# Recommendation tower: the first tile's table loads, broadcasts and splits rearranged

## The edit

Broadcasts 0 to 2 of the ids go out from ScalarE's queue instead of SyncE's, the first of them ahead of the row numbers and the unit matrix. Each table is moved by one DMA with a run of 4 KB per partition instead of two with runs of 1 KB; W2 and the dense W1 come by one DMA each as well. The first two tables are put into `rows[1]`, the gather buffer of the second half tile, so that five tables can be on their way; GpSimd waits for two low parts before it gathers into that buffer. The ids of the second half come after the first two tables. ScalarE copies each raw table into two PSUM banks (those of the products or of the layers, in turn) after it has rounded it, and VectorE subtracts the rounded table from that copy, in two halves of 512 columns. VectorE makes the first two low parts between the halves of the first one-hot.

```diff
-        staged = [staging[:, 0:STAGE], staging[:, STAGE:2 * STAGE], work[:, at[1]:at[1] + STAGE]]
+        places = [staging[:, 0:STAGE], staging[:, STAGE:2 * STAGE], work[:, at[1]:at[1] + STAGE]]
+        def staged(n):
+            if n < FIRST_PLACES:            # FIRST_PLACES = 2
+                v = STAGE // P
+                return rows[1][:, n * v:(n + 1) * v, :].rearrange("p v d -> p (v d)")
+            return places[n % STAGES]
...
+        def raw_banks(l):
+            if l % 2 == 0:
+                return [bank[:].rearrange("p q j -> p (q j)") for bank in ps_g]
+            return [bank[:] for bank in ps_h]
...
             def place_free(n):
-                if n >= STAGES:
+                if n >= FIRST_PLACES + STAGES:
                     sp.wait_ge(lo_made, n - STAGES + 1)
-            for u in range(SUBS):
-                sp.dma_start(idx[:, 0, u], by_place[:, 0, u]).then_inc(first_ids_in[u], 16)
-            load_spread(0)
+            sp.dma_start(idx[:, 0, 0], by_place[:, 0, 0]).then_inc(first_ids_in[0], 16)
             for l in range(NL):
                 place_free(l)
-                to = staged[l % STAGES].rearrange("p (a b x) -> p a b x", b=2, x=2 * P)
-                frm = small_tables[:, l].rearrange("p (a b e) d -> p a b (e d)", b=2, e=2)
-                for half in range(2):
-                    sp.dma_start(to[:, :, half, :], frm[:, :, half, :]).then_inc(staged_in[l % STAGES], 16)
-                if l in (2, 3, 5, 7):
-                    load_spread((l + 1) // 2)
+                sp.dma_start(staged(l).rearrange("p (c d) -> p c d", c=CHUNKS), small_tables[:, l]
+                             ).then_inc(item_in(l), 16)
+                if l == 1:
+                    sp.dma_start(idx[:, 0, 1], by_place[:, 0, 1]).then_inc(first_ids_in[1], 16)
+                if l in (5, 7):
+                    load_spread(sp, (l + 1) // 2)
...
                     pool.wait_ge(first_ids_in[n], 16)
+                    if n == 1:
+                        pool.wait_ge(lo_made, FIRST_PLACES)
...
             def round_table(l):
-                round_item(l, table_hi[:, l].rearrange("p c d -> p (c d)"), staged[l % STAGES])
+                raw = staged(l)
+                round_item(l, table_hi[:, l].rearrange("p c d -> p (c d)"), raw)
+                if l >= 2:
+                    act.wait_ge(lo_made, l - 1)
+                for h, bank in enumerate(raw_banks(l)):
+                    nc.scalar.copy(bank, raw[:, h * STAGE // 2:(h + 1) * STAGE // 2]).then_inc(raw_copied, 1)
...
+            load_spread(act, 0)
+            act.dma_start(rown_sb[:], row_numbers).then_inc(rown_in, 16)
+            load_spread(act, 1)
+            load_spread(act, 2)
             act.dma_start(eye_sb[:], eye).then_inc(eye_in, 16)
-            act.dma_start(rown_sb[:], row_numbers).then_inc(rown_in, 16)
...
             def split_table(l):
-                split_item(l, table_lo[:, l].rearrange("p c d -> p (c d)"), staged[l % STAGES],
-                           table_hi[:, l].rearrange("p c d -> p (c d)"))
+                dve.wait_ge(hi_made, l + 1)
+                dve.wait_ge(raw_copied, 2 * l + 2)
+                hi = table_hi[:, l].rearrange("p c d -> p (c d)").bitcast(F32)
+                lo = table_lo[:, l].rearrange("p c d -> p (c d)")
+                for h, bank in enumerate(raw_banks(l)):
+                    part = slice(h * STAGE // 2, (h + 1) * STAGE // 2)
+                    last = nc.vector.tensor_tensor(lo[:, part], bank, hi[:, part], ALU.subtract)
+                last.then_inc(lo_made, 1)
...
-            make_onehots(0, 0)
-            for l in range(4):
-                split_table(l)
+            make_onehots(0, 0, range(0, 2))
+            split_table(0)
+            split_table(1)
+            make_onehots(0, 0, range(2, UNITS))
+            split_table(2)
+            split_table(3)
             make_onehots(0, 1)
```

More of the change, by code:

```diff
@@ L65 @@
 STAGES = 3
+FIRST_PLACES = 2
 STAGE = CHUNKS * P
@@ L200, in build_dlrm_tower @@
         small_in = sem("small_in")
+        first_staged_in = [sem(f"first_staged_in{n}") for n in range(FIRST_PLACES)]
         staged_in = [sem(f"staged_in{n}") for n in range(STAGES)]
@@ L203, in build_dlrm_tower @@
         summed = sem("summed")
+        raw_copied = sem("raw_copied")
         hi_made = sem("hi_made")
@@ L253, in regroup_back, with load_spread, item_in, wait_item @@
                                 back[n, 0:r]).then_inc(regrouped, 16)
+        def load_spread(queue, n):
+            t, pair = divmod(n, LB)
+            if n >= SPREADS:
+                queue.wait_ge(onehot_made, (n - SPREADS + 1) * UNITS)
+            queue.dma_start(spread_place(n), looked_ids[2 * pair:2 * pair + 2, t * TILE:(t + 1) * TILE]
+                         .partition_broadcast(P)).then_inc(spread_in[n % SPREADS], 16)
+        def item_in(n):
+            return first_staged_in[n] if n < FIRST_PLACES else staged_in[n % STAGES]
+        def wait_item(engine, n):
+            engine.wait_ge(item_in(n), 16 if n < FIRST_PLACES else ((n - FIRST_PLACES) // STAGES + 1) * 16)
+        def raw_banks(l):
+            if l % 2 == 0:
+                return [bank[:].rearrange("p q j -> p (q j)") for bank in ps_g]
+            return [bank[:] for bank in ps_h]
         block = ctx.enter_context(nc.Block())
@@ L260, in _ @@
         def _(sp):
[L261 to L267, removed]
             def load_x(t):
@@ L278, in place_free @@
             def place_free(n):
-                if n >= STAGES:
+                if n >= FIRST_PLACES + STAGES:
                     sp.wait_ge(lo_made, n - STAGES + 1)
-            for u in range(SUBS):
-                sp.dma_start(idx[:, 0, u], by_place[:, 0, u]).then_inc(first_ids_in[u], 16)
-            load_spread(0)
+            sp.dma_start(idx[:, 0, 0], by_place[:, 0, 0]).then_inc(first_ids_in[0], 16)
             for l in range(NL):
                 place_free(l)
-                to = staged[l % STAGES].rearrange("p (a b x) -> p a b x", b=2, x=2 * P)
-                frm = small_tables[:, l].rearrange("p (a b e) d -> p a b (e d)", b=2, e=2)
-                for half in range(2):
-                    sp.dma_start(to[:, :, half, :], frm[:, :, half, :]).then_inc(staged_in[l % STAGES], 16)
-                if l in (2, 3, 5, 7):
-                    load_spread((l + 1) // 2)
+                sp.dma_start(staged(l).rearrange("p (c d) -> p c d", c=CHUNKS), small_tables[:, l]
[4 more added lines that the diff above has]
+                    load_spread(sp, (l + 1) // 2)
             place_free(W2)
-            for k in range(0, M1, 2):
-                sp.dma_start(staged[W2 % STAGES].rearrange("p (k n) -> p k n", k=M1)[:, k:k + 2],
-                             w2.rearrange("(k p) n -> p k n", p=P)[:, k:k + 2]).then_inc(staged_in[W2 % STAGES], 16)
+            sp.dma_start(staged(W2).rearrange("p (k n) -> p k n", k=M1), w2.rearrange("(k p) n -> p k n", p=P)
+                         ).then_inc(item_in(W2), 16)
             place_free(WD)
-            for h in range(2):
-                sp.dma_start(staged[WD % STAGES].rearrange("p (h n) -> p h n", h=2)[:, h], w1_dense[:, h]
-                             ).then_inc(staged_in[WD % STAGES], 16)
+            sp.dma_start(staged(WD).rearrange("p (h n) -> p h n", h=2), w1_dense).then_inc(item_in(WD), 16)
             sp.wait_ge(lo_made, W2 + 1)
-            load_spread(LB)
-            load_spread(LB + 1)
+            load_spread(sp, LB)
+            load_spread(sp, LB + 1)
             for n, r in enumerate(ROWS):
@@ L310, in _ @@
                 if t == 1:
-                    load_spread(now + 2)
-                    load_spread(now + 3)
+                    load_spread(sp, now + 2)
+                    load_spread(sp, now + 3)
                 regroup_out(sp, t - 1)
-                load_spread(now + 4)
+                load_spread(sp, now + 4)
                 regroup_back(sp, t - 1, range(len(ROWS)))
@@ L319, in _ @@
                     for pair in range(3):
-                        load_spread(now + LB + pair)
+                        load_spread(sp, now + LB + pair)
                     load_x(t + 1)
-                    load_spread(now + LB + 3)
+                    load_spread(sp, now + LB + 3)
             t = tiles - 1
@@ L595, in round_item @@
             def round_item(n, to, frm):
-                act.wait_ge(staged_in[n % STAGES], (n // STAGES + 1) * 32)
+                wait_item(act, n)
                 nc.scalar.copy(to, frm).then_inc(hi_made, 1)
             def round_table(l):
-                round_item(l, table_hi[:, l].rearrange("p c d -> p (c d)"), staged[l % STAGES])
+                raw = staged(l)
[4 more added lines that the diff above has]
+                    nc.scalar.copy(bank, raw[:, h * STAGE // 2:(h + 1) * STAGE // 2]).then_inc(raw_copied, 1)
             def load_x(t):
                 act.dma_start(x[:, t, :], dense[:, t * TILE:(t + 1) * TILE]).then_inc(x_in[t], 16)
```

(15 more changed lines are left out.)

## What the kernel has to compute

```python
e = stack([tbl_f[ids[:, f]] for f in range(26)], axis=1)    # 2048 x 26 x 128, tables of 1000 to 125000 rows
sd = einsum('bfd,bd->bf', e, x)                             # x: dense features, 2048 x 128
ss = einsum('bfd,bgd->bfg', e, e)
z  = concat([x, sd, ss[:, iu, ju]], axis=1)                 # the upper triangle, 325 pairs
h  = relu(concat([z, x], axis=1) @ W1 + b1)                 # 607 -> 512
h  = relu(h @ W2 + b2)                                      # 512 -> 256
y  = h @ W3                                                 # 2048 x 1
```

## Where the time went without the edit

| | |
|---|---|
| median of the timed runs | 390.24 us |
| profiled execution, its own time | 387.64 us |
| its span | 385.8 us |
| TensorE matmul busy | 334.4 us (87%) |
| GpSimd busy | 270.0 us (70%), and 0.30 us between any two gathers |
| VectorE busy | 216.7 us (56%) |
| ScalarE busy | 113.2 us (29%) |
| DMA engines, 10 to 30 us | 95 to 97% busy, 257 and 283 GB/s |
| TensorE's granted clock, mean | 0.942 of full speed |

### Its profile

One profiled execution on the slowest core, in us unless ns is written; L12 is line 12 of the kernel. 1 busy time (PEld: TensorE's weight loads), 2 busy tenths in 40 slices (PEclk: granted clock), 3 DMA queues, 4 the chain that ended last, 5 costly groups with the idle time before them and its releaser, 6 DMA issues.

```text
span 385.8 us, 13901 instructions
## 1 busy us (share of the span) xinstructions
PE 334.4 (87%) x6224; PEld 314.9 (82%) x6224; DVE 216.7 (56%) x456; ACT 113.2 (29%) x206; POOL 270.0 (70%) x260
## 2 busy tenths in 40 slices
PE   0469849796989999899969999999999999999556
PEld 0469748796979998799969999999899989999455
DVE  1679736492437843495527934794469455943112
ACT  1434400332312243113412233223421432134213
POOL 5788877787777777777777777777777777772000
PEclk9997969699889999899998999999999999999959
DMA  4998469489265533565257742663266426521310
GB/s 137 265 282 234 115 105 184 118 148 128 65 171 113 120 88 82 148 143 119 58 79 159 151 102 66 170 152 101 60 171 146 113 60 169 116 51 31 95 41 0
DMA packets 43726, 46.81 MB, mean 121 GB/s; under 512 B 8844, under 2 KB 39188, under 8 KB 43668
## 3 DMA queue, kind: packets, MB, share of 16 engines
q1 hardware_dynamic: 32375, 28.44, 33.5%
q0 software_dynamic: 8192, 16.79, 16.8%
q10 hardware_dynamic: 3101, 0.70, 0.9%
HBM read 38.82 MB, written 7.09 MB: 119 GB/s over the span
## 4 chain that ended last, share of the span: by engine, by line
PE 82%; DMA 8%; issue 4%; DVE 2%; ACT 2%; ACTq 1%; SPq 1%
PE ps_v L376 19%; PE ps_v L378 18%; PE ps_g L407 13%; PE ps_v L390 8%; PE ps_h L422 8%; PE ps_h L423 6%; PE ps_h L439 3%; DMA staging<-in_small_tables 2%; DMA work<-in_small_tables 2%; PE ps_h L455 2%; DMA staging<-in_looked_ids 2%; PE ps_h L376 1%; PE ps_h L378 1%; DMA grams_out<-work 1%; PE ps_h L431 1%
## 5 line engine op out<-in xcount | busy, mean ns | idle before, releaser
L346 POOL DMA_INDIRECT rows<-in_tbl,idx x256 | 269.8, 1054 | 80.2 <-issue 76.8
L376 PE MATMUL ps_v<-onehot,table_hi 128*128 128x256 f32 x608 | 157.1, 297 | 20.3 <-DVE table_lo L750 14.7
L378 PE MATMUL ps_v<-onehot,table_lo 128*128 128x256 f32 x608 | 153.4, 291 | 0.0
L376 PEld LDWEIGHTS ps_v<-onehot,table_hi 128*128 128x128 f32 x608 | 121.9, 200 | 21.1 <-DVE table_lo L750 18.4
L378 PEld LDWEIGHTS ps_v<-onehot,table_lo 128*128 128x128 f32 x608 | 122.0, 201 | 0.0
L691 DVE TENSOR_SCALAR onehot<-spread,rown_sb 128x512 fp32r<-128x512 int32 x216 | 95.3, 497 | 20.0 <-PE ps_v L378 10.4
L558 ACT COPY vectors<-ps_v 128x512 f32<-128x512 f32 x70 | 44.5, 650 | 158.8 <-PE ps_v L378 128.2
L407 PE MATMUL ps_g<-vectors 128*32 128x27 f32 x4096 | 58.4, 199 | 15.4 <-issue 14.5
L407 PEld LDWEIGHTS ps_g<-vectors 128*32 128x32 f32 x4096 | 49.1, 115 | 26.9 <-issue 18.1
L733 DVE TENSOR_TENSOR r_lo<-work,r_hi 128x256 fp32r<-128x256 f32 x32 | 13.7, 427 | 66.8 <-ACT r_hi L587 59.7
L691 DVE TENSOR_SCALAR onehot<-staging,rown_sb 128x512 fp32r<-128x512 int32 x96 | 42.5, 498 | 13.1 <-PE ps_v L378 6.9
(11 more groups left out here) (48 smaller groups left out, 264.5 us busy)
## 6 DMA issues: line engine op xcount, KB each, us to landing
spread<-in_looked_ids SPq DMA_DIRECT2D x27, 256.0 KB
grams_out<-work SPq DMA_DIRECT2D x8, 864.0 KB, 4.4
rows<-in_tbl,idx POOLq DMA_INDIRECT x256
staging<-in_small_tables SPq DMA_DIRECT2D x14, 256.0 KB, 6.4
staging<-in_looked_ids SPq DMA_DIRECT2D x12, 256.0 KB
work<-in_small_tables SPq DMA_DIRECT2D x6, 256.0 KB, 6.9
x<-in_dense SPq DMA_DIRECT2D x6, 128.0 KB
work<-grams_out SPq DMA_DIRECT2D x8, 78.0 KB
```

The source lines that it names most:

```text
L346: nc.gpsimd.indirect_dma_start(rows[u][:, v, :], None, tables[f], bass.IndirectOffsetOnAxis(ap=idx[:, t, u, f:f + 1], axis=0),).then_inc(r ...
L376: nc.tensor.matmul(to, table_hi[:, l, chunk, :], a, start=chunk == 0 and h == 0, stop=False, skip_group_check=True)
L378: last = nc.tensor.matmul(to, table_lo[:, l, chunk, :], a, start=False, stop=chunk == CHUNKS - 1, skip_group_check=True)
```

## Measured

New time over old: 0.9914, so faster.

The ratio of the changed kernel to the kernel before is 0.9914, 95% interval 0.9887 to 0.994; with 390.44 us before, that is 387.1 us. The ratios with an interval in this document leave out executions over 1.5% above the fastest of their kernel, which are nine of 20 of the changed kernel, whose fastest is a lone 383.08 us, but only two of 20 before, so this ratio flatters the change. Over all 20 runs of each the medians are 388.64 and 390.44 us (0.995), a gain of 1.8 us. Single executions spread over 6 us before and 13 us after.

What follows compares the result with a forecast made beforehand. The prediction took TensorE and GpSimd's 256 gathers to pace the kernel together; of gains of 5 to 7 us (GpSimd) and 2.5 to 5 us (TensorE) the smaller counts: 390.2 - 4 = 386.2 us, range 382.8 to 389.2.

Steps and rivals of the forecast that it cites:

- The hold on GpSimd: GpSimd in the first tile: splits reading SBUF hold a gather until they end; ten cost about 6 us, 7 with one pair.
- The last gather 5 to 7 us sooner: End of GpSimd's gathers: if a split that reads PSUM doesn't hold GpSimd, the last gather comes 5 to 7 us sooner.
- TensorE 2.5 to 5 us earlier when the second tile's first broadcast is asked for: First tile: of 2 to 6 us that faster tables could give, 2.5 to 5 us kept at that point.
- The first lookup: Start of the first tile: broadcasts on the other queue, five places and longer runs bring it 2 to 3 us earlier.
- ScalarE's work on a table: First tile: grows from one cast of 1.04 us to that plus two copies of 0.61 us each, 2.3 us.
- the prediction's strongest rival: First tile: ScalarE's 10 x 1.2 us of copies before the splits delay lookups, about 392.5 us; chance of slower 0.07.
- Both must move: End of the kernel: GpSimd and TensorE must both move; an earlier TensorE alone gains at most about half a microsecond.
- the smaller gain counts: Whole kernel: of the two gains, TensorE's 2.5 to 5 us is the smaller and sets the time, 390.2 - 4 us.
- The prediction's other half: End of the kernel: an earlier TensorE alone meets the same last gather and gains at most about half a microsecond.

## Looking back

### Why the prediction was right in its size and wrong in one of its two terms

The main cause of the gain is that VectorE no longer holds GpSimd in the first tile, in a kernel whose earliest end was set by GpSimd's gathers. With the low parts made from PSUM and nothing else changed, the kernel took 387.63 us, against 391.18 us for the kernel before; with the rearranged loads and nothing else it took 392.26 us. With eight gathers of the second tile taken out of the kernel before, some 10 us of GpSimd's work at 1.25 us each, it took 385.62 us. These are medians over all runs; the ratios worked out as in the section on the result are 0.987 (0.9809 to 0.993), 0.9986 (0.9949 to 1.0024) and 0.984 (0.9786 to 0.9893). Of 39 runs of the kernel before and 12 with the loads alone, none was under 387.5 us; of 21 of the changed kernel 7 were, of 6 with the PSUM copies alone 2, and of 6 with eight gathers fewer 5.

The record shows no gain at the lowest granted clocks. Where TensorE's mean granted clock was 0.955 to 0.960 of full speed, the median was 390.3 us before (seven executions whose clock is on record) and 386.9 us after (five); at 0.951 or 0.952 it was 391.3 us (five) and 388.5 us (seven); where the clock was 0.947 or less, 391.5 us (eight) and 391.9 us (six). That fits a bound by the gathers, which a quick TensorE meets and a slow one doesn't. The executions are few, though, and the first trace of before took 387.64 us at 0.942. A rival, that the runs of the changed kernel were only granted a higher clock, does not explain the gain, since at 0.951 and above the difference stands at an equal clock.

**The hold on GpSimd: right, mechanism and size.** The prediction read a gather of 3.55 us beside two low parts as a gather that stands until VectorE is done, and put the ten low parts at 6 to 7 us. In the first trace of before, nine gathers began inside low parts or up to 0.3 us ahead of one; eight of them ended 0.8 to 0.9 us after the low part, and took 7.4 us longer in all than at 0.94 us each. In the two traces of the changed kernel gathers that begin inside a table's low part take 0.94 to 0.98 us, and the 33rd gather, the first of the second tile, begins at 46.63 and 46.30 us (two traces), against 53.88 and 52.46 us before: 6 to 7 us earlier. The Trainium skill says under "SBUF — State Buffer", section "Who interferes with whom", that a VectorE instruction with two SBUF inputs contends with a GpSimd instruction that reads SBUF, and one with at most one SBUF input, outside some modes, does not. The traces agree, if a gather counts as an instruction that reads SBUF: 3.55 us beside two such instructions, 0.94 us beside the same subtraction with one input in PSUM. The subtraction was also cut into two halves, of 0.68 us instead of 1.22, and no run tells the two apart; but with the first input in PSUM the gathers show hardly any hold, and the low part of W2, still made from SBUF in the changed kernel, held a gather to 1.54 us.

**The last gather 5 to 7 us sooner: right in one pair of traces.** It ended at 350.48 and 352.68 us before, and at 347.95 and 346.64 us after, 2.5 and 6.0 us sooner in the order they were taken. In the first of the changed kernel's traces GpSimd waited 3.8 us for TensorE to free its buffers, 2.9 us more than before; that is the larger part of the 4.7 us that its lead lost after the 33rd gather. With the PSUM copies alone the last gather ended at 350.47 us, no sooner than in the first trace of before.

**TensorE 2.5 to 5 us earlier when the second tile's first broadcast is asked for: wrong.** The first lookup, which the prediction put 2 to 3 us earlier, began 0.5 to 0.6 us earlier (14.65 and 14.34 us before, 14.02 and 13.80 us after), and the low part of W2, which releases that broadcast, began 0.8 and 2.2 us later (46.54 and 46.36 us before, 47.38 and 48.53 us after). The loads alone brought it forward by 2.9 us, to 43.63 us; the PSUM copies alone put it back by 5.0 us, to 51.58 us. The two add up to 2.1 us later, near what the whole change shows. ScalarE's work on a table was priced rightly, at 2.3 us against a measured cast of 1.05 us and two copies of 1.10 us together; the mis-sized term is what this work costs the tile, which the prediction set below what the faster tables give. The traces show a way, though no run isolates it: a place in the staging buffer comes free when its low part is made, and the low part now waits for the copies. The cast of the tenth table began at 34.14 us with the loads alone, but at 37.03 and 38.20 us in the changed kernel, about when it had begun before (37.70 and 37.00 us). So the mechanism of the prediction's strongest rival, copies that delay the first tile's lookups and bring 392.5 us, came about by the end of the tile, but the time did not.

**"Both must move", and the smaller gain counts: wrong, and it is the step that failed.** The prediction held that GpSimd's gathers and TensorE end together, so that a TensorE that gains nothing would have meant no gain. The forecast of 4 us less came near the measured 3.4 us (0.0086 x 390.44; 1.8 us over all runs) by luck, because the smaller of the two gains was taken from the wrong term. TensorE was not a second bound of the same height: with eight gathers left out and TensorE's work untouched, the kernel before took 5.6 us less. In a second trace of the kernel before (388.87 us) TensorE stood 3.1 us for gathered rows, 1.6 us of it at the last gather, and the span ended 34.4 us behind that gather's end; with the loads alone it stood 9.9 us and the span ended 34.3 us behind. The first trace showed no such wait because it came from an execution of 387.64 us, at the bottom of that kernel's times, in which TensorE came to the last gather's rows some 2.1 us after that gather's end, half a microsecond later than in the two traces in which it could go on 1.6 us after it. The prediction's other half, that an earlier TensorE alone gains nothing, is not shown cleanly: with the loads alone TensorE was 2.9 us ahead in the first tile and gained nothing, but there the gathers were later too (the 33rd at 58.05 us).

**What stays open.** TensorE has idle stretches before its products that end with nothing the profile shows, 14.5 and 13.6 us in all before, 16.8 and 17.7 us after, and they cover part of any difference of 2 us between two traces. How soon after the last gather TensorE can go on differs too: 1.6 us in two traces with such a wait, 3.4 us in the one with the PSUM copies alone. Whether the loads add anything to the PSUM copies was not resolved: 0.9914 with both and 0.987 with the copies alone lie in each other's noise. Nor was it resolved whether the later first tile costs the changed kernel something: without eight gathers it took 386.9 us, and the kernel before without them 385.62 us, six runs each.

### What to carry to other kernels

When GpSimd issues a long row of indirect DMAs back to back, look at which VectorE instructions its long ones stand beside; moving one operand of a two-input instruction to PSUM can free it: here the kernel gained although ScalarE's copies cost the first tile 5.0 us. When two streams seem to end together, measure the bound by taking work out of one of them: eight gathers left out took 5.6 us off the kernel before, which its first trace, without a wait for rows, did not suggest. And read the bound from more than one execution where the times spread: the wait of 3.1 us that mattered is missing from the trace of the quickest one.

### What was not expected of the hardware

A gather can stand through several VectorE instructions in a row: with the rearranged loads and the low parts made from SBUF, one took 5.93 us beside two low parts and eight one-hots. Even with the low parts in PSUM one gather took 3.16 us, beside eight one-hots, though most gathers that met one-hots took 1.2 to 1.3 us. And not every meeting costs: in the kernel before, a gather that began at 15.72 us, 0.03 us after a low part read from SBUF had begun, still took 0.94 us. No run here explains these three.
